# Rescheduled set-up, side work and state products in a fused adaLN, selective-scan and FFN block

## What was changed

The 22 small products of `S wb` (FFN constants) are split over three slots, and VectorE takes their result two slots later. In the first preparation TensorE transposes ahead of `S W`, makes `z`'s first half ahead of `bc` and its second half behind it, drops one group of warming transposes, and ScalarE treats the first half ahead of `bc`. A VectorE product covers both halves in one instruction, issued after the first scan of the next state. GpSimd's `F nmr` stands one slot earlier. GpSimd takes 5, 7, 7 and 10 products. The third chunk's FFN (CLOSING) is drawn one to four slots together, with two of its four `down` groups at slot 14 and two at 17; the second chunk's last `down` groups and output go by a new table, LATER.

```diff
-POOL_C = [[3, 5, 7, 9, 11, 13]] + [[1, 3, 5, 7, 9, 11, 13]] * (NCH - 3) + [[1, 3, 5, 6, 7, 10, 13]] + [[1, 2, 4, 5, 7, 8, 10, 12, 13]]
+POOL_C = [[4, 6, 9, 11, 13]] + [[1, 3, 5, 7, 9, 11, 13]] * (NCH - 3) + [[1, 3, 5, 6, 7, 10, 13]] + [[1, 2, 4, 5, 7, 8, 10, 12, 13, 14]]
 PLAN gpsimd
-        (11, "F u"), (-1, "F nmr"), (4, "K nmr"),
+        (11, "F u"), (-2, "F nmr"), (4, "K nmr"),
 FIRST vector
-        (6, "S equal"), (16.5, "S mod2"), (17.5, "S gb"), (20.5, "S wb"), (31, "S same"),
+        (6, "S equal"), (16.5, "S mod2"), (17.5, "S gb"), (22.5, "S wb"), (31, "S same"),
 FIRST scalar
-        (4, "F bc"), (4, "F chi"),
-        (5, "F abs0"), (5, "F exp0"), (6, "F zb0"), (6, "F ln0"), (6, "F abs1"), (6, "F exp1"), (7, "F zb1"), (7, "F ln1"),
+        (4, "F abs0"), (4, "F exp0"), (4, "F zb0"), (5, "F bc"), (5, "F chi"), (6, "F ln0"), (6, "F abs1"), (6, "F exp1"), (7, "F zb1"), (7, "F ln1"),
 FIRST tensor
-        (0, "S warm"), (0, "S warm"), (0, "S xpT"), (0, "S mod"), (1, "S W"), (2, "F xT"),
-        (2, "S warm"), (2, "F bc"), (3, "F z"), (5, "F sp"), (5, "S brow"), (16, "S mod2"), (17, "S gb"), (18, "S wb"),
+        (0, "S warm"), (0, "S warm"), (0, "S xpT"), (0, "S mod"), (1, "F xT"), (1, "S W"),
+        (2, "F z0"), (2, "F bc"), (3, "F z1"), (5, "F sp"), (5, "S brow"), (16, "S mod2"), (17, "S gb"), (18, "S wb0"), (19, "S wb1"), (20, "S wb2"),
+LATER = {"vector": [(19, "K out0"), (22, "K out1")], ...
+    "tensor": [(18, "K down0"), (18, "K down1"), (21, "K down2"), (21, "K down3")],
+    "sync": [(19, "K out0"), (23, "K out1")]}
 CLOSING vector
-        (1.5, "K x2"), (1.5, "K st0"), (2, "K st1"), (2, "K agg"), (6.5, "K lo0"), (7, "K lo1"),
-        (13, "K hdn5"), (13.5, "K hdn0"), (14, "K hdn1"), (16.5, "K hdn2"), (16.5, "K hdn3"), (16.5, "K hdn4"),
+        (1.5, "K x2"), (1.5, "K st0"), (2, "K st1"), (2, "K agg"), (5.5, "K lo0"), (6, "K lo1"),
+        (11.5, "K hdn5"), (11.5, "K hdn0"), (12, "K hdn1"), (12.5, "K hdn2"), (13, "K hdn3"), (13, "K hdn4"),
 CLOSING scalar
-        (9.5, "K gate2"), (10.5, "K gate3"), (10.5, "K gate4"), (11.5, "K mixed"), (12.5, "K silu"),
+        (8.5, "K gate2"), (8.5, "K gate3"), (9, "K gate4"), (9.5, "K mixed"), (10.5, "K silu"),
 CLOSING tensor
-        (11, "K up0"), (12, "K up1"), (14, "K up2"), (14, "K up3"), (15, "K up4"),
-        (17, "K down0"), (17, "K down1"), (17, "K down2"), (17, "K down3"),
+        (9, "K up0"), (10, "K up1"), (12, "K up2"), (12, "K up3"), (12, "K up4"),
+        (14, "K down0"), (14, "K down1"), (17, "K down2"), (17, "K down3"),
+WB_PARTS = [range(0, 4), range(4, 8), range(8, 2 * FULL + 1)]
 def finish(chunk, name):
-    if chunk == 0 and name[:4] in ("down", "out0", "out1"):
-        return SPREAD
+    if chunk < NCH - 2 and name[:4] in ("down", "out0", "out1"):
+        return SPREAD if chunk == 0 else LATER
-            def times_c(c, n, h):
+            def times_c(c, n):
                 S, j = CHUNK[c], c * N + n
-                if h == 0:
-                    dve.wait_ge(row_ready, rows_upto(c) + DVE_C[c].index(n) + 1)
-                dve.wait_ge(scan_done, upto_scan(c, n, h))
-                nc.vector.tensor_tensor(drv[j % RING_DRV][:, h, 0:S], state[j % RING_STATE][:, h, 0:S],
-                                        rows_ps[:, 0:S], ALU.mult).then_inc(prod_dve, 1)
+                dve.wait_ge(row_ready, rows_upto(c) + DVE_C[c].index(n) + 1)
+                dve.wait_ge(scan_done, upto_scan(c, n, HALVES - 1))
+                nc.vector.tensor_tensor(drv[j % RING_DRV][:, :, 0:S], state[j % RING_STATE][:, :, 0:S],
+                                        rows_ps[:, 0:S].unsqueeze(1).to_broadcast([P, HALVES, S]),
+                                        ALU.mult).then_inc(prod_dve, 1)
                     for h in range(HALVES):
                         ...
-                        for c, m in lagged(step, n, KEEP_LAG):
+                        for c, m in lagged(step, n, KEEP_LAG) if h == 0 else ():
                             if m in DVE_C[c]:
-                                times_c(c, m, h)
+                                times_c(c, m)
+            def wb_part(part):
+                if part == 0:
+                    take(("S wb", 0, 0))
+                    pe.wait_ge(ffn_loaded, 64)
+                    pe.wait_ge(*emptied(("S mod2", 0, 0)))
+                to, i, k = side_bank(("S wb", 0, 0))
+                for j in WB_PARTS[part]:
+                    for k in range(HALVES):
+                        ins = nc.tensor.matmul(to[:, j:j + 1], ffn_sb[:, k, j * P:(j + 1) * P], mod[:, 6 + k:7 + k],
+                                               start=k == 0, stop=k == HALVES - 1)
+                if part == len(WB_PARTS) - 1:
+                    ins.then_inc(side_full[i], 1)
```

More of the change, by code:

```diff
@@ L109 @@
 }
+LATER = {
+    "vector": [
+        (19, "K out0"), (22, "K out1"),
+    ],
+    "gpsimd": [],
+    "scalar": [],
+    "tensor": [
+        (18, "K down0"), (18, "K down1"), (21, "K down2"), (21, "K down3"),
+    ],
+    "sync": [
+        (19, "K out0"), (23, "K out1"),
+    ],
+}
 CLOSING = {
     "vector": [
-        (1.5, "K x2"), (1.5, "K st0"), (2, "K st1"), (2, "K agg"), (6.5, "K lo0"), (7, "K lo1"),
-        (13, "K hdn5"), (13.5, "K hdn0"), (14, "K hdn1"), (16.5, "K hdn2"), (16.5, "K hdn3"), (16.5, "K hdn4"),
+        (1.5, "K x2"), (1.5, "K st0"), (2, "K st1"), (2, "K agg"), (5.5, "K lo0"), (6, "K lo1"),
+        (11.5, "K hdn5"), (11.5, "K hdn0"), (12, "K hdn1"), (12.5, "K hdn2"), (13, "K hdn3"), (13, "K hdn4"),
         (18, "K out0"), (18, "K out1"),
@@ L120 @@
     "scalar": [
-        (3, "K rstd"), (4.5, "K xn0"), (5, "K xn1"), (6, "K hi0"), (6.5, "K hi1"), (8.5, "K gate0"), (8.5, "K gate1"),
-        (9.5, "K gate2"), (10.5, "K gate3"), (10.5, "K gate4"), (11.5, "K mixed"), (12.5, "K silu"),
+        (3, "K rstd"), (3.5, "K xn0"), (4, "K xn1"), (5, "K hi0"), (5.5, "K hi1"), (7.5, "K gate0"), (7.5, "K gate1"),
+        (8.5, "K gate2"), (8.5, "K gate3"), (9, "K gate4"), (9.5, "K mixed"), (10.5, "K silu"),
     ],
     "tensor": [
[3 rows of a table removed]
[3 rows of a table added]
     ],
@@ L181 @@
 PLACE_CLOSING = {
-    "K h2T": (0, 1), "K gate0": 2, "K gate1": 0, "K gate2": 1, "K gate3": 2, "K gate4": 0, "K mixed": 1,
-    "K up0": 2, "K up1": 0, "K up2": 1, "K up3": 2, "K up4": 0, "K down": (1, 2),
+    "K h2T": (0, 2), "K gate0": 0, "K gate1": 2, "K gate2": 1, "K gate3": 0, "K gate4": 2, "K mixed": 1,
+    "K up0": 0, "K up1": 2, "K up2": 1, "K up3": 0, "K up4": 2, "K down": (1, 2),
 }
@@ L208, in finish @@
 def finish(chunk, name):
-    if chunk == 0 and name[:4] in ("down", "out0", "out1"):
-        return SPREAD
+    if chunk < NCH - 2 and name[:4] in ("down", "out0", "out1"):
+        return SPREAD if chunk == 0 else LATER
     return FINAL if chunk == NCH - 1 else CLOSING if chunk == NCH - 2 else PLAN
 def side_tasks(engine, step, slot):
-    for plan in (PLAN, FIRST, SPREAD, CLOSING, FINAL):
+    for plan in (PLAN, FIRST, SPREAD, LATER, CLOSING, FINAL):
         for start, task in plan[engine]:
@@ L275, in bank_uses @@
                     uses = [(("K down", c, blk // 2), place["K down"][blk // 2])] if blk % 2 == 0 else []
-                elif name == "warm":
+                elif name in ("warm", "wb1", "wb2"):
                     uses = []
+                elif name == "wb0":
+                    uses = [(("S wb", c, 0), place["S wb"])]
+                elif name in ("z0", "z1"):
+                    uses = [(("F z", c, int(name[1])), PLACE_FIRST["F z"][int(name[1])])]
                 else:
@@ L440, in rows_upto, with upto_prod @@
             return sum(map(len, DVE_C[:c]))
-        def upto_prod(c, n, h=HALVES - 1):
+        def upto_prod(c, n):
             if n in POOL_C[c]:
                 return prod_pool, sum(map(len, POOL_C[:c])) + POOL_C[c].index(n) + 1
-            return prod_dve, (rows_upto(c) + DVE_C[c].index(n)) * HALVES + h + 1
+            return prod_dve, rows_upto(c) + DVE_C[c].index(n) + 1
         def u_made(c):
@@ L1094, in take @@
                     pe.wait_ge(scan_done, UNITS * HALVES)
-                    pe.wait_ge(prod_dve, rows_upto(NCH) * HALVES)
+                    pe.wait_ge(prod_dve, rows_upto(NCH))
                 return to, side_full[i]
@@ L1107, in setup @@
                         nc.tensor.transpose(decay[RING_DECAY - 1][:, 0:P], ident[:, :], ident[:, :])
+                    return
+                if name[:2] == "wb":
+                    wb_part(int(name[2:]))
                     return
@@ L1144, in setup @@
                                                start=True, stop=True)
[L1145 to L1152, removed]
                 elif name == "same":
@@ L1190, in side_work @@
                     product(("F bc", c, 0), S, 2 * N, lambda k: xbc_sb[:, k, :], lambda k: hmod[:, c % 2, k, 0:S])
-                elif name == "z":
+                elif name in ("z", "z0", "z1"):
                     pe.wait_ge(*emptied(("S W", 0, 0)))
@@ L1194, in side_work @@
```

(6 more changed lines are left out.)

## What the kernel has to compute

```python
def ssm(x, ...):                         # D_STATE 16, DT_RANK 128
    dt, B, C = split(x @ x_proj_w.T)
    delta = softplus(dt @ dt_proj_w.T + dt_proj_b)
    # per token t: h = exp(delta_t * A) * h + delta_t * B_t * x_t;  y_t = (h * C_t).sum(n) + D * x_t
def ffn(x):
    return ((silu(x @ gate_w.T * gate_s) * (x @ up_w.T * up_s)) @ down_w.T) * down_s
sa, ca, ga, sb, cb, gb = (silu(c) @ wmod).split(6)      # ga, gb clamped to |.| >= 0.25
x = x + ga * ssm(layernorm(x) * (1 + ca) + sa)
x = x + gb * ffn(layernorm(x) * (1 + cb) + sb)
```

## Where the time went without the edit

| what | before |
|---|---|
| time, median of 3 (lowest to highest) | 325.35 us (325.25 to 325.63) |
| the profiled execution's own time | 325.3 us |
| span of the profiled execution | 323.4 us |
| mean granted TensorE clock | 0.841 |
| TensorE matmul busy | 257.2 us (80%) |
| VectorE busy | 258.4 us (80%) |
| GpSimd busy | 226.9 us (70%) |
| ScalarE busy | 184.1 us (57%) |
| 70 half products on VectorE (L952) | 46.3 us, 662 ns each |
| 4 whole-width adds on VectorE (L877, 128x1024, PSUM operand) | 1.21 to 1.22 us each |
| waits of VectorE on ScalarE's decay | 13.9 us in 5 |
| waits of VectorE on `rows_ps` | 9.1 us in 5 |

### One profiled run, no edit

One profiled execution on the slowest core, in us unless ns is written; L12 is line 12 of the kernel. 1 busy time (PEld: TensorE's weight loads), 2 busy tenths in 40 slices (PEclk: granted clock), 3 DMA queues, 4 the chain that ended last, 5 costly groups with the idle time before them and its releaser, 6 DMA issues. The chain is left out here.

```text
span 323.4 us, 3838 instructions
## 1 busy us (share of the span) xinstructions
PE 257.2 (80%) x1231; PEld 192.4 (60%) x1231; DVE 258.4 (80%) x365; ACT 184.1 (57%) x294; POOL 226.9 (70%) x113
## 2 busy tenths in 40 slices
PE   7884999727366985965999998839897986888995
PEld 7652996415254653743857676628685864665874
DVE  3599569999568899979999999699989996952320
ACT  2687547765154885896258947932364795141400
POOL 1008969999997999799569996996499999000000
PEclk9985569985557899875699999776999795999999
DMA  7849617594264445392425733725536600001002
GB/s 249 310 99 166 146 56 221 107 224 135 72 87 70 98 106 98 78 145 40 130 68 73 162 100 101 151 41 158 104 98 142 120 0 0 0 2 65 2 0 69
DMA packets 33173, 33.09 MB, mean 102 GB/s; under 512 B 14912, under 2 KB 20224, under 8 KB 33152
## 3 DMA queue, kind: packets, MB, share of 16 engines
q1 hardware_dynamic: 32736, 32.01, 44.0%
q10 hardware_dynamic: 416, 0.81, 0.8%
HBM read 30.40 MB, written 2.36 MB: 101 GB/s over the span
## 5 line engine op out<-in xcount | busy, mean ns | idle before, releaser
L624 POOL TENSOR_TENSOR drv<-u,brow 128x1024 f32<-128x1024 f32 x63 | 147.7, 2366 | 18.3 <-DVE u L899 16.7
L977 DVE TENSOR_TENSOR_SCAN state<-decay,last,drv 128x512 f32<-128x512 f32 x96 | 119.6, 1269 | 14.2 <-ACT decay L812 13.9
L812 ACT ACTIVATE decay<-delta,A 128x512 f32<-128x512 f32 x128 | 87.4, 687 | 75.8 <-DVE state L977 74.4
L1293 PE MATMUL sums<-ident,drv 128*128 128x128 f32 x512 | 76.9, 306 | 5.0 <-POOL drv L636 4.6
L1293 PEld LDWEIGHTS sums<-ident,drv 128*128 128x128 f32 x512 | 67.0, 158 | 17.3 <-issue 8.8
L636 POOL TENSOR_TENSOR drv<-state,crow 128x1024 f32<-128x1024 f32 x29 | 68.5, 2362 | 11.2 <-DVE state L977 11.1
L952 DVE TENSOR_TENSOR drv<-state,rows_ps 128x512 f32<-128x512 f32 x70 | 46.3, 662 | 9.1 <-PE rows_ps L1267 9.1
L1267 PE MATMUL rows_ps<-c_parts,sel 64*128 64x512 f32 x35 | 21.0, 599 | 37.4 <-DVE drv L952 37.4
L977 DVE TENSOR_TENSOR_SCAN state<-decay,drv 128x512 f32<-128x512 f32 x32 | 37.8, 1208 | 0.1
L1214 PE MATMUL side<-h_hi,ffn_hi 128*128 128x512 f32 x76 | 31.6, 502 | 6.2 <-DVE gates L924 5.2
L1267 PEld LDWEIGHTS rows_ps<-c_parts,sel 64*128 64x128 f32 x35 | 7.7, 219 | 47.5 <-DVE drv L952 38.0
(11 more groups left out here) (142 smaller groups left out, 299.9 us busy)
## 6 DMA issues: line engine op xcount, KB each, us to landing
brow<-bc_dram SPq DMA_DIRECT2D x31, 512.0 KB, 5.6
crow<-bc_dram SPq DMA_DIRECT2D x13, 512.0 KB, 6.5
resid<-in_x SPq DMA_DIRECT2D x4, 512.0 KB, 5.1
out<-resid SPq DMA_DIRECT2D x8, 256.0 KB, 2.2
gates<-in_wmod ACTq DMA_DIRECT2D x1, 768.0 KB, 6.1
gates<-in_wmod SPq DMA_DIRECT2D x1, 768.0 KB, 7.9
last<-state SPq DMA_DIRECT2D x48, 1.0 KB, 2.2
crow<-bc_dram SPq DMA_DIRECT2D x3, 256.0 KB, 4.6
```

The lines of the kernel that those rows point to most:

```text
L624: nc.gpsimd.tensor_tensor(drv[j % RING_DRV][:, :, 0:S], u[:, c % 2, :, 0:S], b.unsqueeze(1).to_broadcast([P, HALVES, S]), ALU.mult).then_i ...
L812: nc.scalar.activation(decay[i % RING_DECAY][:, 0:S], delta[:, c % 2, h, 0:S], ACT.Exp, scale=A[:, h * N + n:h * N + n + 1]).then_inc(deca ...
L977: nc.vector.tensor_tensor_scan(state[j % RING_STATE][:, h, 0:S], decay[i % RING_DECAY][:, 0:S], drv[j % RING_DRV][:, h, 0:S], before, ALU. ...
L1293: ins = nc.tensor.matmul(sums[:, b * D + h * P:b * D + (h + 1) * P], of[:, h, b * P:(b + 1) * P], ident[:, :], is_transpose=True, start=Fa ...
```

## A guess before measuring

VectorE was taken to set the pace up to the last scan, TensorE the end behind it. The terms, 5 - 1 + 4.5 + 1.5 + 6 + 5.5 = 21.5 us, less 4 us for coupling, gave 308 us, range 302 to 316.

## Measured

The kernel now needs 3.2% less time.

| what | before | after |
|---|---|---|
| time, median of 4 runs each on the same chip (lowest to highest) | 325.49 us (325.25 to 326.65) | 315.12 us (314.61 to 315.64) |
| ratio, 95% interval | | 0.9675 (0.9646 to 0.9703) |
| span of the profiled execution | 323.4 us | 312.8 us |
| TensorE, VectorE, GpSimd, ScalarE busy | 257.2, 258.4, 226.9, 184.1 us | 248.9, 256.8, 227.0, 183.7 us |
| waits of VectorE on ScalarE's decay | 13.9 us | 12.0 us |

The kernel became 10.4 us faster. VectorE's busy time fell by only 1.6 us; the rest is time in which it stood idle, between the scans and behind them. In the changed kernel the scan is L995, VectorE's product L969, GpSimd's drive L642 and product L654, nmr L617, the FFN constants L1130, a C row L1294, an add L1320, `down` L1273 and L1274, the last transposes L1207, and the residual add that closes a chunk L895.

A forecast was written before the change was run, and what follows sets the result against it.

The forecast's parts named there:

- Two `down` groups moved out of the tail, 6 us: Tail: xn_K's transposes wait behind four down groups of about 3 us; moving two to slot 14 saves 6 us.
- That moving the two groups costs nothing elsewhere: Last scanned chunk: the sum has no separate charge for the two down groups moved to slot 14.
- the 1 us forecast for product 14: Product 14 on GpSimd: a smaller term, a gain of 1 us.
- The block of FFN constants cut in three, 5 us, less 1 us for a product added to VectorE: Chunk 0: thirds of about 3.3 us fit beside the scans, about 5 us back; VectorE's sixth product costs some 1 us.
- GpSimd's nmr_F, on which the next chunk's decays wait, one slot earlier, 4.5 us: nmr_F, until 88.16 us, runs some 5 us sooner; nearly all of VectorE's 4.56 us wait goes, 4.5 us in the sum.
- A whole product in place of two halves: 1.5 us from the sums at the border and 1 us more: C row and adds go before the next chunk's second scan: 1.5 of 2.49 us saved; whole products save 1 us more.
- Shorter waits on C rows and on the second chunk's output, 3 us: Among the smaller terms: shorter waits on C rows and on the second chunk's output gain 3 us.
- Half a microsecond in the first preparation: First preparation: a smaller term, a gain of 0.5 us.
- The 4 us taken off because VectorE and GpSimd are coupled: Both nearly full between 45 and 280 us, so part of one's gain becomes waits for the other: 4 us off.
- The strongest way to slower, a crowded last chunk that eats all gains: Last scanned chunk: drawn-together FFN stalls VectorE; with GpSimd's ten products it eats all gains, about 327 us; slower 0.03.

The follow-up runs named there:

- run 34: Not a follow-up run: the words come from "TensorE had run 34 warming transposes", a count of transposes since 1.5 us.

## Review

### Why the prediction was right, and where its sum was wrong

I forecast 308 us, between 302 and 316, and the kernel took 315.12 us: faster, as said, by 10.4 us and not by 17.5. It lies 0.9 us inside the upper bound, and the width of the range, not the sum, put it there. The main causes of the gain are two. Behind the last scan the last chunk's transposes lost two of the four `down` groups ahead of them, which made the tail 6.0 us shorter. At the border from chunk 0 to chunk 1 VectorE lost two waits, 4.56 us for ScalarE's decay and 1.9 of 2.49 us for the sums, 6.7 us with all that belongs to it. Chunks 1 and 2 gave another 2.1 us. The last scanned chunk got 3.2 us longer, the start of the scans 0.3 us later, and a table load took 0.5 us in the tail.

- **Two `down` groups moved out of the tail, 6 us: right in size.** From chunk 3's residual add to the last transposes it is 12.1 us before and 6.1 us after. Half a microsecond was lost behind it, as ScalarE's silu table load, 1.28 us, no longer hides. The Trainium skill, "ScalarE: Activation LUTs", section "What ACT_TABLE_LOAD costs", puts the load itself at about 1283 ns for every set; the trace agrees. The further 1380 ns or so that the section adds for a drain do not show here: the next activation starts 0.02 us behind the load.
- **That moving the two groups costs nothing elsewhere: the step that failed.** I had the last scanned chunk gain from its product of state 14, which went to GpSimd, and from shorter waits; it got 3.2 us longer. The moved groups are 6 us of TensorE work just ahead of the last C row and the last adds, and VectorE waited 1.70 and 2.42 us. With all four groups put back behind the scans, the residual add came 2.5 us earlier and the kernel took 318.72 us; so the moved groups win 5.5 us and cost 2.5. With the third chunk's whole FFN drawn as before the kernel took 320.44 us; 2.8 us of that is the redraw's by the trace, and about 1.5 us without a wait of 1.26 us that the old FFN tables got from the second chunk's moved `down` groups. With the redraw alone on the kernel before, nothing sure was gained in time (ratio 0.9964, interval 0.9925 to 1.0003), and 1.3 us by the trace. No run isolates the 1 us forecast for product 14.
- **The block of FFN constants cut in three, 5 us, less 1 us for a product added to VectorE: the second step that failed.** I took it that the parts fit beside the scans. TensorE was busy without a gap from 33 to 50 us in both kernels, so 5.4 us of other waits followed at once, and by state 9 of chunk 0 VectorE was 0.9 us late: chunk 0 gave nothing where 4 us were forecast. What the split gives comes at the border. With the constants back in one slot the kernel took 317.81 us, 2.7 us more (1.6 us in the trace, less a later start), because VectorE then makes state 4 later and GpSimd, which had no wait from 45 to 135 us in the changed kernel, is 2.0 us late with its products. With ten of the constants' 22 matmuls left out the kernel took 314.07 us, which the intervals don't tell from the changed kernel (by the trace 1.1 us less): VectorE was 2.5 us ahead until GpSimd's product held it at the border. So at the border GpSimd takes back what VectorE wins beyond about 1.1 us, an estimate from that one trace.
- **GpSimd's nmr_F, on which the next chunk's decays wait, one slot earlier, 4.5 us: the wait went, but the place is not why.** With nmr_F back in its old slot the kernel took 316.05 us, and the trace has 0.5 us for it. GpSimd reached that place 2.7 us sooner anyway (85.42 us against 88.16), and VectorE came 1.1 us later. Several parts of the change took away the same wait. Undone one at a time, and less each kernel's later start, they put VectorE back behind the border by 1.6 us (constants in one slot), 2.2 us (products in halves), 0.7 us (one product more on GpSimd) and 0.5 us (nmr_F's slot): 5.0 of some 6.4 us won there (6.1 us, and the 0.3 us by which the scans began later). The product by itself made no sure difference in time (315.52 us).
- **A whole product in place of two halves: 1.5 us from the sums at the border and 1 us more: right in size.** With products in halves again the kernel took 317.66 us, 2.5 us more, with a wait of 2.50 us in place of 0.59 for chunk 0's sums.
- **Shorter waits on C rows and on the second chunk's output, 3 us: half right.** In chunks 1 and 2 the C-row waits went, 1.37 + 0.74 + 0.65 = 2.8 us, but the waits for decays there grew from 5.8 to 7.7 us; with products in halves both stood as before (2.9 and 5.8 us). The wait for the second chunk's output did not get shorter, 1.38 + 0.83 us against 1.82.
- **Half a microsecond in the first preparation: it did not come.** `z`'s first half came ahead of B and C, but the first scan started at 25.4 us and not 25.0. The path runs over the FFN weights: VectorE compares them ahead of the C rows and delta, waits 1.09 us for ScalarE's ffn_hi, and ffn_hi waited for the weights' transfer, so the comparison started at 16.80 us and not 16.45. Why the transfer landed later in this execution, no run shows.
- **The 4 us taken off because VectorE and GpSimd are coupled: too little, in the right place.** The parts summed to 21.5 us and 10.4 came.

The strongest way to slower, a crowded last chunk that eats all gains, was the right place to look, and it ate 3.2 us.

### What to carry to other kernels

When work is moved off the tail into a stage that still runs, charge it there as well: look at what the engine has to deliver last in that stage (here one C row and the last five states' adds), and count the moved work against it. When two engines are nearly full and feed each other, a stall that goes on one is worth no more than the other's slack (here 2.5 us won on one engine left 1.1), and removing the same wait by several means pays once. A wait taken off in one place can come back in another: of 2.8 us of C-row waits, 1.9 came back as waits for decays. A block cut into pieces gains nothing on an engine that has no gap around it, unless something that another engine waits for now comes between the pieces.

### What the runs showed of the hardware

TensorE's clock ahead of the first scan differs between executions of the same program. The windows view, of the changed kernel and then of the one with the third chunk's FFN as before:

```profile
8.00:14.00 6.00, 5.03 (x39) 4.40 (x38) 3.04 (x18) 3.25 (x6) 0.00 (x0) 1.00 1.05 369
14.00:20.00 6.00, 5.26 (x12) 1.41 (x10) 4.91 (x11) 5.84 (x8) 0.00 (x0) 1.00 0.13 47
```

```profile
8.00:14.00 6.00, 6.00 (x38) 5.82 (x37) 1.63 (x11) 3.56 (x6) 0.00 (x0) 0.69 1.06 377
14.00:20.00 6.00, 5.03 (x7) 1.44 (x7) 5.17 (x15) 3.06 (x3) 0.00 (x0) 0.50 0.15 55
```

The programs are the same up to there, and the first scan starts at 25.4 us in one and at 28.5 in the other. In both TensorE had run 34 warming transposes since 1.5 us, with pauses of less than 0.5 us up to 8 us. Five of the ten profiled executions have a mean clock below 1.00 from 8 to 14 us (0.69 to 0.77); their first scans start at 25.6 to 28.5 us, those of the others at 25.0 to 25.7. The kernel before with the redraw alone, which still has the warming group that the change drops, showed it too (0.70 from 8 to 14 us, first scan at 27.5), so the dropped group is not shown to be the cause. The Trainium skill, "TensorE: Matmul & The Clock Gate", section "What's actually happening", says that the gate's window runs free of the kernel's start, so that the same kernel may see the change at another point each time; that would fit, and no run here shows the window. The section puts the variation of the change at 500 ns either way; the two executions above differ by more, as one has 1.00 for all of 8 to 20 us and the other 0.69 and then 0.50. This may be why the runs of single programs here spread over up to some 4 us; with one profiled execution of each that is not shown. It is a reason to compare stretch by stretch.

A VectorE product of 128x1024 from SBUF and PSUM takes 1.20 us, and two of 128x512 take 0.66 us each; but back to back the next instruction starts 1.11 us behind the first kind and 0.58 us behind the second. So joining two halves saves 2 x 0.58 - 1.11 = 0.05 us of the engine, and not the 0.12 us that the durations suggest. The Trainium skill, "VectorE: DVE Perf Modes", section on the TRN2 errata, has (N+151)/0.96 ns for a float32 tensor_tensor, of which 151/0.96 ns, 0.16 us, is a fixed cost. By that formula a product of 512 columns would take 0.69 us and one of 1024 columns 1.22 us, which is an estimate. `u`, from two SBUF operands of 512 columns, takes 0.69 us; the products with one operand in PSUM take a little less, 0.66 and 1.20 us, and most of the fixed cost does not show in the pace of a full queue.
